# One core, attention with a mixture of experts: direct copies into the first pair, an index table in eight groups, and another order in the units with rows

## The edit

- **Direct copies.** Pair 0 is no longer read back from DRAM: 16 DMAs of 8 partitions each (`copy_part`, `COPIES`) go from the tile `stage` into `qk0`, ten issued by SP ahead of the stores of chunks 0 and 1 and six by ACT. `stage` gets another layout, and the high and low parts of chunks 2 and 3 may overwrite it only when these copies have landed.
- **Order of the front.** PE projects q, k of both chunks ahead of v. ACT takes the two transposes without waiting for the scaled bias; that bias has its own semaphore and is scaled between the two norms on DVE. DVE's statistics of batch 2 go ahead of the cutting. POOL fills the constant rows of pair 0 first and those of the other three only after the remainders of chunks 0 and 1.
- **Bridging products.** 4 new ones (`GAP`) between the transposes and the projections, 22 instead of 28 after the logits, and fills in the slots 0, 1, 2 instead of 1 and 18 to 21.
- **Chunk jobs.** Chunk 2 is no longer done ahead of the first maximum; the jobs of chunks 2 to 7 go into slots 3 to 22 (units -11 to -1).
- **Routing and index table.** `route` moves two units later (units -3 to 8), `ranks` from -1 to 1. Two `match_tiles` each stand in units 9 and 10, `match_places` in 15 to 22. `number_tiles` starts when all four tables are there. `slot_rows` is cut into eight groups of 8 products, one at the end of each of the units 16 to 23, in a bank of the scores; ACT copies the result, DVE finishes it in unit 25.
- **Units with rows.** In `ROWS_DOWN` the maximum (0, 0) stands ahead of piece (1, 0), and (0, 1) ahead of piece (1, 2).

The diff, cut to its core:

```diff
-BRIDGE = 28
+GAP = 4
+BRIDGE = 22
+COPIES = 16 * 16
 ROWS_DOWN = (("piece", 0, 0), ("score", 1, 0), ("piece", 0, 1), ("max", 1, 0), ("piece", 0, 2), ("score", 1, 1), ("piece", 0, 3),
-             ("max", 1, 1), ("score", 0, 0), ("piece", 1, 0), ("max", 0, 0), ("piece", 1, 1), ("score", 0, 1),
-             ("piece", 1, 2), ("max", 0, 1), ("piece", 1, 3))
+             ("max", 1, 1), ("score", 0, 0), ("max", 0, 0), ("piece", 1, 0), ("score", 0, 1), ("piece", 1, 1),
+             ("max", 0, 1), ("piece", 1, 2), ("piece", 1, 3))
-CHUNK_AT = {(-LX, 0): [(_job, 2) for _job in ("turn", "lg", "q", "k", "v")]}
-for _c in range(3, NC):
-    for _job, _slot in (("turn", 2 * (_c - 3)), ("lg", 2 * (_c - 3) + 1), ("q", 3 * (_c - 2)), ("k", 3 * (_c - 2) + 1), ("v", 3 * (_c - 2) + 2)):
+CHUNK_AT = {}
+for _c in REST:
+    for _job, _slot in (("turn", 2 * _c - 1), ("lg", 2 * _c), ("q", 3 * _c - 1), ("k", 3 * _c), ("v", 3 * _c + 1)):
-FILL_AT = [(_slot // 2 - LX, 2 * (_slot % 2)) for _slot in (1, 18, 19, 20, 21)]
+FILL_AT = [(_slot // 2 - LX, 2 * (_slot % 2)) for _slot in range(3)]
-LOGITS_AT = NC - 4 - LX
-ROUTE_AT = {r - 5: r for r in range(12)}
+LOGITS_AT = NC - 1 - LX
+ROUTE_AT = {r - 3: r for r in range(12)}
-RANKS_AT = -1
-MATCH_AT = {7 + i: i for i in range(12)}
-IDX_AT = 24
+RANKS_AT = 1
+MATCH_AT = {9: (0, 1), 10: (2, 3)} | {15 + i: (4 + i,) for i in range(8)}
+IDX_AT = range(16, 24)
...
+        def copy_part(engine, c, h, n):
+            first = 4 + 4 * (c % 2)
+            of = (slice(first, first + 3, 2), slice(first + 1, first + 4, 2), slice(first, first + 4, 3), slice(first + 1, first + 3))[n]
+            engine.dma_start(qk[0][64 * h + D * n:64 * h + D * n + D, :, c * CH:(c + 1) * CH].bitcast(F32),
+                             stage[h * D:(h + 1) * D, of, :]).then_inc(qk_in[0], 16)
...
         def _(sp):
+            sp.wait_ge(hi_ready, 2)
+            for h in range(2):
+                copy_part(sp, 0, h, 0)
+            sp.wait_ge(lo_ready, 2)
+            for n in range(1, 4):
+                for h in range(2):
+                    copy_part(sp, 0, h, n)
+            sp.wait_ge(lo_ready, 4)
+            for n in range(2):
+                copy_part(sp, 1, 0, n)
             store_parts(0)
             store_parts(1)
-            for p in range(NQ - 1):
+            for p in range(1, NQ - 1):
                 load_pair(p)
...
         def _(pool):
-            for s in range(NQ):
+            pads(0)
...
+            pool.wait_ge(lo_ready, 4)
+            for s in range(1, NQ):
+                pads(s)
...
             def number_tiles(k):
-                pool.wait_ge(match_step, 2 * k + 2)
+                pool.wait_ge(match_step, 4)
...
         def _(act):
-            act.wait_ge(const_step, NE + 2)
             take_turn(0)
             take_turn(1)
+            act.wait_ge(const_step, NE + 2)
             take_q(0)
             take_k(0)
-            take_v(0)
             take_q(1)
             take_k(1)
+            take_v(0)
             take_v(1)
             act.wait_ge(hi_ready, 4)
-            act.dma_start(k_dram[:, 2, :, CH:2 * CH], hi_st[:, 1, 1, :]).then_inc(parts_stored[1], 16)
+            copy_part(act, 1, 1, 0)
+            act.wait_ge(lo_ready, 4)
+            for h, n in ((1, 1), (1, 2), (1, 3), (0, 2), (0, 3)):
+                copy_part(act, 1, h, n)
...
+                if u == IDX_AT[-1] + 1:
+                    act.wait_ge(s_filled, s_full("idx"))
+                    act.activation(idx_two, ps[:, BANK_OF["idx",], 0:2 * TILES], ACT.Copy).then_inc(s_read, 1)
...
         def _(dve):
             norm(0)
+            dve.wait_ge(bias_in, 16 * 3)
+            dve.tensor_scalar(bcol[:, 3:4], bcol[:, 0:1], SCALE, None, ALU.mult).then_inc(const_step, 1)
             norm(1)
-            dve.wait_ge(small_in, 16 * 5)
-            dve.tensor_scalar(bcol[:, 3:4], bcol[:, 0:1], SCALE, None, ALU.mult).then_inc(const_step, 1)
...
         def _(pe):
+            for _ in range(GAP):
+                pe.matmul(ps[:, 6, 0:P], ident[:, :], ident[:, :], start=True, stop=True)
...
-            def slot_rows():
-                bank = x_room(X_NO["idx",])
-                pe.wait_ge(places_ready, 8)
+            def slot_rows(i):
+                bank = s_room("idx") if i == 0 else BANK_OF["idx",]
+                pe.wait_ge(places_ready, i + 1)
                 pe.wait_ge(tiles_ready, 4)
...
-                    pe.wait_ge(qk_in[p % NQ], LOADS * (p // NQ + 1))
-                    pe.wait_ge(pads_ready, 4 * NQ + 2 * max(p - NQ + 1, 0))
+                    pe.wait_ge(qk_in[p % NQ], loads_done(p))
+                    pe.wait_ge(pads_ready, 4 * min(p + 1, NQ) + 2 * max(p - NQ + 1, 0))
```

More of the change, by code:

```diff
@@ L126, in plain @@
             order.append(job)
-    for job in (("turn", 0), ("turn", 1), ("q", 0), ("k", 0), ("v", 0), ("q", 1), ("k", 1), ("v", 1)):
+    for job in (("turn", 0), ("turn", 1), ("q", 0), ("k", 0), ("q", 1), ("k", 1), ("v", 0), ("v", 1)):
         plain(job)
@@ L152, in numbers @@
             x_no["ranks",] = len(x_no)
-        if u == IDX_AT:
-            x_no["idx",] = len(x_no)
+        if u == IDX_AT[0]:
+            opened.append(("idx",))
+        if u == IDX_AT[-1]:
+            filled.append(("idx",))
+        if u == IDX_AT[-1] + 1:
+            read.append(("idx",))
         for a in range(2):
@@ L201, in build @@
         probs = sb("probs", [P, NPB, 2, 2, CH])
-        stage = sb("stage", [P, 3, 2, 2, CH])
-        qk_st, hi_st, lo_st = (stage[:, k] for k in range(3))
-        in_tiles = (stage[:, :, :, :, :].rearrange("p k s z t -> p (k s z t)").bitcast(BF16)[:, 0:2 * NT * 2 * TILES]
+        stage = sb("stage", [P, 12, CH])
+        qk_st = stage[:, 0:4, :].rearrange("p (s z) t -> p s z t", s=2)
+        parts = stage[:, 4:12, :].rearrange("p (s z k) t -> p s z k t", s=2, z=2)
+        hi_st, lo_st = (parts[:, :, :, k, :] for k in range(2))
+        in_tiles = (stage[:, :, :].rearrange("p n t -> p (n t)").bitcast(BF16)[:, 0:2 * NT * 2 * TILES]
                     .rearrange("p (k n w t) -> p k n w t", k=2, n=NT, w=2))
@@ L216, in build @@
         idx_f = early[:, 2688 + RW:2688 + RW + TILES]
+        idx_two = early[:, 2688 + RW + TILES:2688 + RW + 3 * TILES]
         iota_i = sb("iota_i", [P, P], I32)
@@ L314, in x_full, with loads_done @@
             return X_NO[job] + 1
+        def loads_done(p):
+            return LOADS * (p // NQ + 1) + (COPIES - LOADS if p % NQ == 0 else 0)
+        def copy_part(engine, c, h, n):
[3 more added lines that the diff above has]
+                             stage[h * D:(h + 1) * D, of, :]).then_inc(qk_in[0], 16)
         block = ctx.enter_context(nc.Block())
@@ L335, in store_parts @@
                 sp.wait_ge(hi_ready, 2 * c + 2)
-                for k in (0, 2) if c != 1 else (0,):
+                for k in (0, 2):
                     sp.dma_start(k_dram[:, k, :, t], hi_st[:, s, 1, :]).then_inc(parts_stored[c], 16)
@@ L349, in load_pair @@
                 t = slice(b * S, (b + 1) * S)
-                for h in range(2) if p > 0 else (0,):
+                for h in range(2):
                     for a in range(2):
@@ L435, in _, with pads @@
             pool.wait_ge(ident_step, 2)
[L436 removed]
+            def pads(s):
                 for h in range(2):
@@ L456, in lower @@
                 pool.wait_ge(parts_stored[c - 2], 80)
+                if c < 4:
+                    pool.wait_ge(qk_in[0], COPIES)
                 for z in range(2):
@@ L985, in _ @@
                 if u in MATCH_AT:
-                    i = MATCH_AT[u]
-                    if i < 4:
-                        match_tiles(i)
-                    else:
-                        match_places(i - 4)
-                if u == IDX_AT:
-                    take_idx()
+                    for i in MATCH_AT[u]:
+                        if i < 4:
+                            match_tiles(i)
+                        else:
+                            match_places(i - 4)
+                if u == IDX_AT[-1] + 2:
+                    make_idx()
                 if u in SUM_AT:
@@ L1087, in ranks @@
                           start=True, stop=True).then_inc(x_filled, 1)
-            def slot_rows():
-                bank = x_room(X_NO["idx",])
-                pe.wait_ge(places_ready, 8)
+            def slot_rows(i):
+                bank = s_room("idx") if i == 0 else BANK_OF["idx",]
+                pe.wait_ge(places_ready, i + 1)
                 pe.wait_ge(tiles_ready, 4)
-                for k in range(2):
-                    for n in range(NT):
-                        mm = pe.matmul(ps[:, bank, 0:2 * TILES], at_places[:, k, n, :], in_tiles[:, k, n, :, :].rearrange("p w t -> p (w t)"),
-                                       start=(k == 0 and n == 0), stop=(k == 1 and n == NT - 1))
-                mm.then_inc(x_filled, 1)
+                k = i // 4
+                for n in range(8 * (i % 4), 8 * (i % 4) + 8):
```

(4 more changed lines are left out.)

44 lines of the change are left out of this document (19 added, 25 removed).

## What the kernel has to compute

```python
x = L0_attn_inputs                                   # (4, 1024, 128), float32
xn = layernorm(x)
# attention: 16 heads of 8 dimensions, 1024 queries and keys per batch
q, k, v = (split_heads(xn @ W + b) for W, b in (Wq bq, Wk bk, Wv bv))
attn = softmax(q @ k^T / sqrt(8)) @ v
x1 = merge_heads(attn) @ Wo + bo
# experts: 8 of them, the 2 with the largest logits for each of the 4096 tokens
logits = xn @ router_w.T
vals, chosen = top_k(logits, 2);  g = sigmoid(vals);  g = g / (g.sum() + 1e-10)
x2 = sum over e of g[e] * ((silu(xn @ w_gate[e]) * (xn @ w_up[e])) @ w_down[e])
return x + x1 + x2
```

## The kernel as it stood

| | us |
|---|---|
| median of 3 runs | 877.51 |
| the profiled execution | 878.5 |
| its span in the profile | 876.8 |
| PE busy | 823.2 (94%) |
| DVE busy | 741.4 (85%) |
| ACT busy | 694.7 (79%) |
| POOL busy | 474.0 (54%) |

### One profiled run, no edit

How to read it: one execution, slowest core, us unless ns; L and a number is a source line. 1 busy time by engine, 2 the same in 40 slices (tenths; PEclk the granted TensorE clock), 3 DMA queues, 4 the chain that set the end, 5 groups by cost and what they waited for, 6 DMA issues and landing times.

```text
span 876.8 us, 20205 instructions
## 1 busy us (share of the span) xinstructions
PE 823.2 (94%) x6745; PEld 442.0 (50%) x6745; DVE 741.4 (85%) x1381; ACT 694.7 (79%) x1520; POOL 474.0 (54%) x670
## 2 busy tenths in 40 slices
PE   7997765799999999999999999999999999999997
PEld 6754222244555555555555565555555555555532
DVE  6589998978989878989888978898988878989834
ACT  3551553668889989989888988898988888988886
POOL 8141035013666656657666656676766756666510
PEclk8997787999999999999999999999999999999999
DMA  5877059022343333343443323334334334342233
GB/s 147 182 227 232 2 122 55 25 70 58 67 103 82 79 85 69 98 93 88 98 94 87 94 66 94 84 70 98 77 94 97 82 96 95 85 93 63 40 92 108
DMA packets 94824, 80.92 MB, mean 92 GB/s; under 512 B 19560, under 2 KB 84320, under 8 KB 94688
## 3 DMA queue, kind: packets, MB, share of 16 engines
q1 hardware_dynamic: 80080, 67.18, 30.0%
q0 software_dynamic: 13632, 11.79, 8.9%
q10 hardware_dynamic: 1008, 0.66, 0.4%
HBM read 58.51 MB, written 22.71 MB: 93 GB/s over the span
## 4 chain that ended last, share of the span: by engine, by line
PE 83%; DVE 12%; issue 2%; ACT 2%; DMA 1%; ACTq 0%; DVEq 0%
PE ps L1139 27%; PE ps L1124 17%; PE ps L1114 15%; PE ps L1186 7%; DVE maxima L919 7%; PE ps L1169 6%; PE ps L1152 2%; PE ps L1025 2%; ACT probs L631 1%; PE ps L1175 1%; DVE xnT L901 1%; PE ps L1202 1%; PE ps L1036 1%; PE ps L1146 1%; PE ps L1030 1%
## 5 line engine op out<-in xcount | busy, mean ns | idle before, releaser
L919 DVE TENSOR_REDUCE maxima<-ps 128x1 f32<-128x512 f32 x1024 | 637.7, 684 | 77.2 <-PE ps L1124 72.0
L631 ACT ACTIVATE probs<-ps 128x512 f32<-128x512 f32 x1024 | 537.6, 608 | 113.1 <-PE ps L1114 110.5
L1124 PE MATMUL ps<-qk 64*128 64x512 f32 x1024 | 406.2, 447 | 38.4 <-DVE maxima L919 37.7
L1114 PE MATMUL ps<-qk 64*128 64x512 f32 x1024 | 375.2, 456 | 2.1 <-ACT probs L631 1.4
L1124 PEld LDWEIGHTS ps<-qk 64*128 64x128 f32 x1024 | 186.4, 188 | 181.3 <-DVE maxima L919 150.1
L1139 PE MATMUL ps<-probs,v_all 128*9 128x512 f32 x2048 | 271.1, 602 | 1.7 <-ACT o_sb L637 1.1
L1114 PEld LDWEIGHTS ps<-qk 64*128 64x128 f32 x1024 | 179.5, 188 | 22.8 <-ACT probs L631 13.5
L526 POOL DMA_INDIRECT acc<-result,idx x71 | 117.6, 1657 | 113.3 <-issue 89.0
L1186 PE MATMUL ps<-xg_T,gu_w 64*128 64x128 f32 x1136 | 155.4, 276 | 0.0
L1186 PEld LDWEIGHTS ps<-xg_T,gu_w 64*128 64x128 f32 x1136 | 145.6, 187 | 8.3 <-ACT result L658 8.1
L1169 PEld LDWEIGHTS ps<-dn_w,hid 64*128 64x128 f32 x568 | 73.5, 186 | 70.8 <-ACT probs L631 51.5
(11 more groups left out here) (150 smaller groups left out, 619.0 us busy)
## 6 DMA issues: line engine op xcount, KB each, us to landing
gu_w<-L_ffn_w_gate SPq DMA_DIRECT2D x71, 128.0 KB
gu_w<-L_ffn_w_up SPq DMA_DIRECT2D x71, 128.0 KB
dn_w<-L_ffn_w_down SPq DMA_DIRECT2D x71, 128.0 KB
qk<-q_parts SPq DMA_DIRECT2D x126, 64.0 KB
qk<-k_parts SPq DMA_DIRECT2D x126, 64.0 KB
k_parts<-stage SPq DMA_DIRECT2D x23, 256.0 KB, 3.4
q_parts<-stage SPq DMA_DIRECT2D x16, 256.0 KB, 3.4
x_sb<-L_attn_inputs SPq DMA_DIRECT2D x4, 512.0 KB, 7.9
```

The lines of the kernel that those rows point to most:

```text
L631: act.activation(probs[:, u % NPB, q, h, :], ps[:, BANK_OF[job], :], ACT.Exp).then_inc(s_read, 1)
L919: dve.tensor_reduce(maxima[:, p % 2, qt, h, k:k + 1], ps[:, x_bank(i), :], AX.X, ALU.max, negate=True).then_inc(x_read, 1)
L1114: pe.matmul(ps[:, bank, :], t[r, 1, kt * P:(kt + 1) * P], t[r, 0, q * CH:(q + 1) * CH], start=True, stop=True).then_inc(s_filled, 1)
L1124: pe.matmul(ps[:, bank, :], t[r, 0, qt * P:(qt + 1) * P], t[r, 1, k * CH:(k + 1) * CH], start=True, stop=True).then_inc(x_filled, 1)
```

## On the chip

The kernel now needs 1.0% less time.

The changed kernel takes 868.71 us (median of 4 runs, 867.53 to 869.75), against 877.44 for the kernel before, measured beside it (4 runs, 876.18 to 879.19). The ratio is 0.9899, with a 95% interval of 0.9875 to 0.9922: 1.0% faster. The forecast was 865.5, with 861 to 869 as its own range. The profiled execution took 869.59 us (span 867.9), 8.9 less than that of before (878.5, span 876.8).

The account below looks back on a forecast made before the run. PE looked like the bound in the expert tiles, with small waits deciding; DVE bound the stage from unit 0, PE the double slots. Terms -6.6 + 1.9 - 3.4 - 1.7 - 2.0 = -11.8 gave 865.7, stated as 865.5 us, range 861 to 869.

Parts of the forecast that it names:

- Step 1: Front, up to the first maxima: direct copies, fewer bridging products and faster norms start the maxima 6.6 us earlier.
- the upper bound of the landing: Front: judged by the old reload's 6.6 us, the direct copies land by 29.5 at the latest, costing 0.8 us.
- Step 2: First maxima to unit 0: 48.5 us against 50.0, gaining 1.5; routing moved behind unit 0 costs 3.4, net +1.9.
- Step 3: Unit 0 to unit 28: index products in eight groups gain 3.4 us, `match_tiles` ahead of POOL's multiplications gains 1.7.
- The index term: Units 16 to 23: eight groups of index products remove DVE's 3.88 us wait, except about 0.5; gain 3.4 us.
- Step 4: Units with rows: the last maximum, waiting for the first reduction, comes 0.11 us earlier; 2.0 us gained in all.
- A: Units with rows: PE itself is the bound, each gains the whole 0.24 us, 17.0 in all; 850.5 us, chance 0.13.
- B: Front: part of its gain lost to late copies, less PE room or late maxima row; 869 to 874, chance 0.17.
- C: First maxima miss pair 0, PE idles, its clock stays low through the double slots: +20 us, 885, chance 0.05.
- D: Up to unit 28: DVE's total work sets the time, so the earlier start becomes idle; 877.5 us, chance 0.03.

Follow-up runs that it names:

- the order undone and alone: Two runs: changed kernel with the old order of pieces in rows units, ratio 0.9900; kernel before with only the new order, ratio 0.9989.
- the experiment on one queue: The changed kernel with all 16 direct copies issued by SyncE, instead of 10 by SyncE and 6 by ScalarE: 874.33 us, ratio 0.9964.

## Afterwards

### Why the prediction was right, and where it was not

**Step 1, the start of the maxima.** Right in its sum, 5.9 us for 6.6, by two terms that were off against each other. The norms gained their 1.5 (0.28 us each). TensorE's list ended at 27.63, a microsecond ahead of the forecast. But an issue of a copy took 0.78 to 0.83 us and not the 0.38 of the earlier trace rows, and the copies landed 4.05 us after the last issue, so TensorE waited 1.74 us for them. That was the upper bound of the landing (29.5), priced at 0.8.

What brought the list forward is in part the clock, on which the forecast of this step had nothing but a cost of 1.1 us for four new products. Before the change it was at the lower level between 13 and 18 us, where the projections stand:

```profile
13.00:18.00 5.00, 5.00 (x12) 2.90 (x13) 2.87 (x11) 2.35 (x4) 4.70 (x6) 0.50 0.00 0
```

Now it is 0.75 there, and 1.00 in eight other profiles with this front. The four new products stand right ahead of this stretch; no run leaves them out, so it is not shown that they raised it. With the clock at 1.00 and the copies as they were, the first maxima begin at 27.19 to 28.14 us, 7.1 to 8.1 earlier than before: the 5.9 of this profile is at the low end, and that it lies so near to 6.6 is partly luck.

**Step 2, the pace to unit 0.** Right in its sum: 48.3 us for 48.5. Unit 0 came at 77.67, forecast 77.2. Its two parts missed in opposite ways: slots 0 to 17 took 33.7 us on TensorE (forecast 32.2), units -3 to -1 then 14.6 (forecast 16.3).

**Step 3, index table and tables.** Right, in the sum to 0.03 us and in its terms. The index term is 3.5 for 3.4, as the experiment shows once the units that ran at a lower clock are taken out. The rest of that stretch (the routing moved behind unit 0, less what `match_tiles` gained) then cost 1.8 for 1.7. How that splits was not measured.

**Step 4, units with rows.** This step failed, and its 2.0 us are most of what the sum lacks (11.8 forecast, 8.9 measured). It said that the last maximum waits for the unit's first reduction, and that the moved maximum brings it 0.11 us forward. It came 0.04 forward (1.63 us into unit 64 before, 1.59 now), and `weigh` 0.01. That bound was near, but not what set the unit: with the first reduction 0.24 us earlier the unit stayed as long. In the old order the piece held up the maximum, and the maximum the last score of its half; that score moved forward by 0.15 us (306.48 - 305.08 = 1.40 to 1.25), and there the first exponential stops it, and the last maximum follows on the same half. The chain of the unit runs through the exponentials. What ScalarE's take gives back, on which step 4 spent its argument, was real: the experiment with the later gate piece took 1.7 us out of it.

**The rivals.** A is out by the order undone and alone. Of B the late copies came true, and the start is 0.7 us behind the forecast; units 16 to 18, where less room on TensorE or a late row of maxima would first show, take 3.5 us each in both kernels. C did not happen in the changed kernel's profile; the experiment on one queue produced it, for at most some 1.5 of its 20 us. D is out: the lead of 5.9 us at the start is 5.9 + 1.75 = 7.65 at unit 0 and 202.48 - 193.10 = 9.38 at unit 28.

### What to carry to other kernels

Two products that lie on different halves of the rows of TensorE did not queue for each other here, so write an order as one list for each half before counting what a move gains; the move changed neither list. A wait is another matter. It holds up what stands behind it on either half: the last score came 0.15 us earlier when the maximum ahead of it no longer stood behind the waiting piece.

A chain that repeats with the same step in three different orders (0.65, 0.33, 0.33) is a better candidate for what sets a unit than the wait that ends last in one order. A transfer is sized by rows of its own shape, the issue and the landing; here the issue of another shape gave half the true time, and the issue alone did not tell the start.

And before the difference of two profiles is put down to an edit, compare the granted clock in the same units: of the 5.0 us between the index table in eight groups and in one piece, 1.5 came from units that the edit doesn't touch.
